# A decoder block on one core: the wait count of one PSUM eviction raised by one

## The chip, the cores and the metric

The program runs on one core of a Trainium2 chip. The metric is the device time of one execution in microseconds (us). The program has five instruction streams: TensorE (PE in the profile, its weight loads PEld), VectorE (DVE), ScalarE (ACT), GpSimd (POOL) and SyncE (SP), which issues the DMAs. Each stream runs in its own order and waits on counting semaphores.

## The reference, cut to what matters

16 batches of 128 x 128 numbers go through 4 layers of cross-attention with a feed-forward part, then through a second block (self-attention with 16 heads plus a mixture of 8 experts), which the change doesn't touch.

```python
for i in range(L):                       # L = 4; D = 128, 16 heads of 64
    q = einsum('bfd,dnh->bfnh', norm(x), Wq[i]) * 64 ** -0.5
    k = einsum('btd,dnh->btnh', ctx, Wk[i])
    v = einsum('btd,dnh->btnh', ctx, Wv[i])
    qs_bias = (relu(dist[..., None] @ Wth[i] + bth[i]) @ Wto[i] + bto[i])[..., 0]   # 32 hidden
    w = softmax(einsum('btnh,bfnh->bnft', k, q) + mask + qs_bias[:, None])
    x = x + einsum('bfnh,nhd->bfd', einsum('bnft,btnh->bfnh', w, v), Wo[i])
    x = x + relu(norm(x) @ Wf1[i] + bf1[i]) @ Wf2[i] + bf2[i]
```

## The kernel before

An item is one batch in one layer. The 64 items (4 layers x 16 batches) are numbered 4g + i, with g the group of four and i = 0 to 3. All engines walk the same steps, t = -1 to 65; the order inside a step is written out by hand. Step t computes the scores and the softmax of item t (`cur`), finishes the attention of item t-1 (`prev`), does the feed-forward of item t-2 (`old`), and prepares k, v and q of item t+1 (`nxt`). Along with that ScalarE computes the relus of the bias of the next group (`relus`, L751), VectorE adds them up in PSUM as bias terms (`terms`, L917), and GpSimd does 8 of the 32 terms by itself. The last group of items has no next group, so steps 60 to 63 have no relus and no bias terms. How many relus and terms stand where in a step depends on t mod 4 (`Z_PLAN`, `TERM_PLAN`): VectorE has one term between inverse(1) and score quad 2 in steps with t mod 4 = 0, 1 or 2, and two where t mod 4 = 3.

The 16 heads are worked in four quads c = 0 to 3, or two octets of 8 heads. For quad c:

- TensorE writes the logits of an octet (L485); VectorE adds the bias, negates and finds the maxima (`score_quad`, L964, `nmax`).
- ScalarE takes four exponentials with their sums (`exps(c)`, L768); VectorE inverts the sums (`inverse(c)`, L972); GpSimd scales the quad (L1368, `normed`).
- TensorE transposes it (`turn(c)`, L495); `keep_turned(c)` copies it into probT: even quads on ScalarE (L775), odd ones on VectorE (L1006).
- `apply(t, octet)` (L509) is 16 matmuls of v and probT into the PSUM bank O, and adds one to `pv_done`; ScalarE copies O to oT (`keep_o`, L780), and TensorE's output projection (L630) reads oT.

v of an item is made in two halves of 512 columns, one for each octet of heads: `values(., 0)` into the bank M1, copied by ScalarE at L806, and `values(., 1)` into M0, copied by VectorE at L1073. `v` has two slots, by the item's parity. So the copy of the first half of item t+1 overwrites what `apply(t-1, 0)` reads, and `after(g, i - 1, 2, 0)` is the count that `pv_done` has once that group is done. M1 is also the bank of the output projection, which waits for the v copy.

TensorE's order in step t: turn(2) of t-1, keys(t+1, 0), the transpose of h2 of t-2, scores(t, 0), first feed-forward matmuls of t-2 (L584), turn(3) of t-1, transpose of h, keys(t+1, 1), values(t+1, 0), second feed-forward matmuls (L607), apply(t-1, 1), scores(t, 1), turn(0), values(t+1, 1), output projection of t-1 (L630), turn(1), queries of t+1 (L517), apply(t, 0).

ScalarE's order: keep_turned(2) of t-1, k copy (L797), relus, exps(0), relus, **v copy (L806)**, exps(1), keep_o of t-1's second octet, keep_turned(0), relus, exps(2), relus, q copy (L820), relus, exps(3), keep_o of t's first octet.

VectorE's order: inverse(3) of t-1, terms, h2T copy (L1030), quad 0, hidden activations (L1041), keep_turned(3), hT copy, inverse(0), quad 1, k copy (L1058), second residual (L1063), terms, inverse(1), terms, quad 2, v copy (L1073), quad 3, first residual (L1079, waits for the output projection), inverse(2), keep_turned(1), moments, terms, q copy (L1092), normalisations (L1000), terms.

Of the kernel before, what the change touches and what calls it, by code (L numbers as in the profile page):

```python
# [100 lines left out]
def wait(eng, sem, value):  # L101

    if isinstance(value, int) and value < 1:
        return
    eng.wait_ge(sem, value)
# [12 lines left out]
def after(g, i, per, k=0):  # L118

    return g * (GROUP * per) + (i * per + k + 1)  # L120


def block_program(nc, x, ctx_in, dist, mask, g_xattn, g_ffn, Wq, Wk, Wv, Wo, Wth, bth, Wto, bto,
                  Wf1, bf1, Wf2, bf2, W_qkv, b_qkv, W_gate, b_gate, W_experts, b_experts, out):
    with ExitStack() as stack:
# [3 lines left out]
        def sem(name):  # L129
            return stack.enter_context(nc.semaphore(name))  # L130
# [119 lines left out]
        pv_done, o_kept, wo_done = sem("pv_done"), sem("o_kept"), sem("wo_done")  # L250
# [39 lines left out]
        def there(g, i):  # L290

            return not isinstance(g, int) or 0 <= GROUP * g + i < UNITS
# [447 lines left out]
        def _(act):  # L740
# [13 lines left out]
            def relus(g, i, q):  # L754
                if i == -1:
                    for k in START_Z[q]:
                        relu(0, Z_BEFORE + k)
                elif there(g, GROUP):
                    for k in Z_PLAN[i][q] if i < GROUP else ():
                        relu(g + 1, k)  # L760

            def exps(g, i, c):

                act.wait_ge(scored, after(g, i, 4, c))
                wait(act, pT_done, after(g, i - 1, 4, c))
                wait(act, inv_done, after(g, i - 1, 4, c))
                for m in range(4):
                    last = nc.scalar.activation(prob[:, c, m, :], score[:, c, m, :], ACT.Exp, bias=nmax[:, c, m:m + 1],  # L768
                                                scale=-1.0, accum_out=rsum[:, c, m:m + 1])
                last.then_inc(exp_done, 1)  # L770

            def keep_turned(g, i, c):
                act.wait_ge(pT_done, after(g, i, 4, c))
                wait(act, pv_done, after(g, i - 1, 2, c // 2))
                nc.scalar.activation(probT[:, c, :], T[0][:, :], copy).then_inc(pT_even, 1)  # L775

            def keep_o(g, i, octet):
                act.wait_ge(pv_done, after(g, i, 2, octet))
                wait(act, wo_done, after(g, i - 2, 1))
                nc.scalar.activation(oT[:, i % 2, 4 * octet:4 * octet + 4, :], O[:, :], copy).then_inc(o_kept, 1)  # L780
# [9 lines left out]
            def step(g, i):  # L790
                nxt, cur, prev = there(g, i + 1), there(g, i), there(g, i - 1)
                if prev:
                    keep_turned(g, i - 1, 2)
                if nxt:
                    act.wait_ge(k_done, after(g, i + 1, 2, 0))
                    wait(act, qk_done, after(g, i - 1, 4, 3))
                    nc.scalar.activation(kT[:, (i + 1) % 2, 0:4, :], M0[:, :], copy).then_inc(k_kept[0], 1)  # L797
                relus(g, i, 0)
                if cur:
                    exps(g, i, 0)  # L800
                relus(g, i, 1)
                if nxt:
                    act.wait_ge(v_done, after(g, i + 1, 2, 0))

                    wait(act, pv_done, after(g, i - 1, 2, 0))
                    nc.scalar.activation(v[:, (i + 1) % 2, 0:512], M1[:, :], copy).then_inc(v_kept[0], 1)  # L806
                if cur:
                    exps(g, i, 1)
                if prev:
                    keep_o(g, i - 1, 1)  # L810
                if cur:
                    keep_turned(g, i, 0)
                relus(g, i, 2)
                if cur:
                    exps(g, i, 2)
                relus(g, i, 3)
                if nxt:
                    act.wait_ge(q_done, after(g, i + 1, 2, 0))
                    wait(act, qk_done, after(g, i - 1, 4, 3))
                    nc.scalar.activation(qT[:, (i + 1) % 2, 0:4, :], M0[:, :], copy, scale=HD ** -0.5).then_inc(q_kept[0], 1)  # L820
                relus(g, i, 4)
                if cur:
                    exps(g, i, 3)
                    keep_o(g, i, 0)
# [23 lines left out]
            def f_step(g, i):  # L848
# [34 lines left out]
                if cur:  # L883
                    f_exps(g, i, 3)
                    f_keep(g, i, 0)
                    f_keep(g, i, 1)

            walk_all(act, step, f_step, ahead)


# [624 lines left out]
```

## Time and profile before

| | |
|---|---|
| runs | 1283.48, 1278.88, 1282.51 us; median 1282.51 |
| profiled execution | 1283.48 us |
| its span, first to last instruction | 1281.5 us |
| mean granted TensorE clock | 0.989 of full speed |
| busy share TensorE, VectorE, ScalarE, GpSimd | 92%, 87%, 82%, 56% |

A busy share counts the time in which the engine has an instruction in work. Times in a timeline are from the span's start; the number in brackets at the end of a row is the idle time of the engine before the instruction, and the arrow names what ended it. Matmuls overlap, and their ends are modelled. Instructions that follow each other on ScalarE and VectorE overlap a little in the records.

### The profile page before, as it was taken

The page shows a single profiled execution, that of the slowest core. Times are in us where ns is not written, and L with a number is a line of the kernel's source. Part 1 is how long each engine was busy: PE and PEld are TensorE (multiplying, and loading weights), DVE is VectorE, ACT ScalarE, POOL GpSimd, SP SyncE. Part 2 cuts the span into 40 slices and gives each one's busy share as a digit, 9 for nine tenths or more (in the row PEclk, how much of TensorE's full clock was granted, in tenths as well). Part 3 has the DMA queues.
Part 4 walks back from the last instruction along what each step waited for, and adds up shares of the span by engine and source line. Part 5 has one row for each costly group of instructions (what it writes and reads, how often), then busy time and mean ns, then how long its engine had stood idle before and what let it go on. Part 6 is the DMA issues. An engine that isn't in the chain of part 4 may idle for free. (4 is left out here: it accounts for less than half of the span.)

```text
span 1281.5 us, 36553 instructions
## 1 busy us (share of the span) xinstructions
PE 1185.2 (92%) x11184; PEld 996.9 (78%) x11184; DVE 1118.6 (87%) x4800; ACT 1055.8 (82%) x3353; POOL 718.3 (56%) x828
## 2 busy tenths in 40 slices
PE   1799999999999999999999999999999999799897
PEld 1588888888888888888888888888888888576665
DVE  4989898999898989898989898989899888489996
ACT  4688888888888888888888888888888866388886
POOL 3666666666666666666666666666666634111110
PEclk9899999999999999999999999999999999799999
DMA  6000000011100000021000000110000000000000
GB/s 197 18 2 18 2 18 2 18 31 38 37 18 2 18 3 18 3 67 36 16 4 10 10 10 10 59 45 10 10 3 25 2 3 2 1 10 19 14 13 10
DMA packets 32320, 26.67 MB, mean 21 GB/s; under 512 B 6648, under 2 KB 27008, under 8 KB 32128
## 3 DMA queue, kind: packets, MB, share of 16 engines
q1 hardware_dynamic: 32128, 24.35, 6.5%
q8 instruction: 92, 1.51, 0.5%
q14 instruction: 100, 0.82, 0.2%
HBM read 23.29 MB, written 1.05 MB: 19 GB/s over the span
## 5 line engine op out<-in xcount | busy, mean ns | idle before, releaser
L768 ACT ACTIVATE prob<-score,nmax 128x128 f32<-128x128 f32 x1024 | 396.3, 390 | 82.1 <-DVE nmax L964 82.1
L1368 POOL TENSOR_TENSOR prob<-prob,rinv 128x512 f32<-128x512 f32 x256 | 266.1, 1040 | 318.4 <-DVE rinv L972 312.9
L751 ACT ACTIVATE relu_z<-dist_g,cst_all 128x512 f32<-128x512 f32 x386 | 294.8, 803 | 12.5 <-DMA dist_g<-in_fside_BxSxS 12.5
L917 DVE SCALAR_TENSOR_TENSOR M<-relu_z,cst_all,M 128x512 f32<-128x512 f32 x370 | 278.8, 754 | 6.8 <-ACT relu_z L751 3.2
L964 DVE CUSTOM_DVE_ANT_0 score<-L,bias 128x128 f32<-128x128 f32 x1024 | 233.1, 284 | 3.2 <-PE L L485 2.3
L768 ACT ACTIVATION_READ_ACCUMULATOR prob<-score,nmax 128x1 f32 x1024 | 194.2, 190 | 0.0
L495 PE MATMUL T<-ident,prob 128*128 128x128 f32 x1024 | 161.0, 280 | 1.1 <-POOL prob L1368 1.1
L485 PE MATMUL L<-kT,qT 64*128 64x128 f32 x2048 | 149.1, 285 | 0.8 <-DVE nmax L964 0.7
L630 PEld LDWEIGHTS M<-wo,oT 128*128 128x128 f32 x1024 | 124.2, 192 | 31.2 <-issue 29.1
L1400 POOL TENSOR_TENSOR pool_acc<-pool_acc,clamped 128x512 f32<-128x512 f32 x110 | 140.5, 1277 | 5.4
L485 PEld LDWEIGHTS L<-kT,qT 64*128 64x128 f32 x2048 | 124.7, 188 | 21.2 <-issue 11.6
L509 PE MATMUL O<-probT,v 128*64 128x128 f32 x2048 | 140.1, 279 | 1.2 <-DVE probT L1006 1.0
L517 PE MATMUL M<-ctxT_all,wk 128*128 128x128 f32 x1024 | 138.5, 280 | 0.7 <-ACT ctxT_all L786 0.7
L538 PE MATMUL M<-wv,ctxT_all 128*128 128x512 f32 x256 | 136.9, 617 | 0.0
L517 PE MATMUL M<-hT,wq 128*128 128x128 f32 x1024 | 126.7, 278 | 4.5 <-DVE v L1073 4.5
L495 PEld LDWEIGHTS T<-ident,prob 128*128 128x128 f32 x1024 | 113.0, 141 | 20.6 <-issue 10.8
L517 PEld LDWEIGHTS M<-ctxT_all,wk 128*128 128x128 f32 x1024 | 127.5, 196 | 1.1 <-ACT ctxT_all L786 1.1
L517 PEld LDWEIGHTS M<-hT,wq 128*128 128x128 f32 x1024 | 121.0, 194 | 6.2 <-issue 6.2
L630 PE MATMUL M<-wo,oT 128*128 128x128 f32 x1024 | 125.0, 276 | 0.9 <-ACT oT L780 0.9
L509 PEld LDWEIGHTS O<-probT,v 128*64 128x64 f32 x2048 | 109.2, 137 | 17.3 <-issue 2.3
L775 ACT ACTIVATE probT<-T 128x512 f32<-128x512 f32 x128 | 75.7, 591 | 46.9 <-PE T L495 46.8
L1381 POOL TENSOR_SCALAR clamp_in<-dist_g,cst_all 128x512 f32<-128x512 f32 x126 | 97.0, 769 | 15.9 <-DVE cst_all L904 9.1
(134 smaller groups left out, 2087.7 us busy)
## 6 DMA issues: line engine op xcount, KB each, us to landing
dist_g<-in_fside_BxSxS SPq DMA_DIRECT2D x16, 256.0 KB, 2.9
mask_g<-in_mask_Bx1x1xS_ff SPq DMA_DIRECT2D x16, 256.0 KB, 3.2
wk<-in_L_xattn_Wk SPq DMA_DIRECT2D x4, 512.0 KB, 3.6
wv<-in_L_xattn_Wv SPq DMA_DIRECT2D x4, 512.0 KB, 3.5
wq<-in_L_xattn_Wq SPq DMA_DIRECT2D x4, 512.0 KB, 3.4
wo<-in_L_xattn_Wo SPq DMA_DIRECT2D x4, 512.0 KB, 4.3
wf<-in_L_xattn_Wf SPq DMA_DIRECT2D x8, 256.0 KB, 2.9
xr<-in_x SPq DMA_DIRECT2D x16, 64.0 KB, 1.9
```

Source lines behind the costliest of these rows:

```text
L485: last = mm(L[r][:, m * P:(m + 1) * P], qT[64 * r:64 * r + 64, s, j, :], kT[64 * r:64 * r + 64, s, j, :], start=True, stop=True)
L495: last = nc.tensor.transpose(T[c % 2][:, m * P:(m + 1) * P], prob[:, c, m, :], ident[:, :])
L509: last = mm(O[64 * r:64 * r + 64, m * P:(m + 1) * P], v[:, i % 2, n * HD:(n + 1) * HD], probT[:, 2 * octet + r, m * P:(m + 1) * P], start= ...
L517: last = mm(dst[:, m * P:(m + 1) * P], w[:, j * P:(j + 1) * P], src, start=True, stop=True)
L538: mm((M0 if a else M1)[:, :], ctxT_of(g, i), wv[:, a * 512:(a + 1) * 512], start=True, stop=True).then_inc(v_done, 1)
L630: last = mm(M1[:, 0:P], oT[:, (i - 1) % 2, j, :], wo[:, j, :], start=j == 0, stop=j == PAIRS - 1)
L751: nc.scalar.activation(relu_z[:, z_slot(g, k), :], dist_g[:, :, :], ACT.Relu, bias=cst(g, C_BTH + k), scale=cst(g, C_WTH + k)).then_inc(z_ ...
L768: last = nc.scalar.activation(prob[:, c, m, :], score[:, c, m, :], ACT.Exp, bias=nmax[:, c, m:m + 1], scale=-1.0, accum_out=rsum[:, c, m:m ...
L917: vec.scalar_tensor_tensor(out=bias_acc[:, :], in0=relu_z[:, z_slot(g, k), :], scalar=weight, in1=bias_acc[:, :], op0=ALU.mult, op1=ALU.ad ...
L964: last = vec.tensor_tensor_reduce(out=score[:, c, m, :], in0=L[c % 2][:, m * P:(m + 1) * P], in1=bias[:, i % GROUP, :], scale=-1.0, scalar ...
L1368: gp.tensor_tensor(prob[:, c, :, :], prob[:, c, :, :], rinv[:, c, :].rearrange("p (m o) -> p m o", o=1).broadcast_to([P, 4, P]), ALU.mult) ...
L1400: gp.tensor_tensor(pool_acc[:, :, :], so_far[:, :, :], clamped[:, k % 2, :].rearrange("p (b t) -> p b t", b=GROUP), ALU.add).then_inc(pool ...
```

## The change

The v copy of ScalarE (L806) waits for one more count of `pv_done`: for the end of apply(t-1, 1), where it waited for that of apply(t-1, 0).

```diff
                 if nxt:
                     act.wait_ge(v_done, after(g, i + 1, 2, 0))
-
-                    wait(act, pv_done, after(g, i - 1, 2, 0))
+                    wait(act, pv_done, after(g, i - 1, 2, 1))
                     nc.scalar.activation(v[:, (i + 1) % 2, 0:512], M1[:, :], copy).then_inc(v_kept[0], 1)
                 if cur:
                     exps(g, i, 1)
```

`after(g, i, per, k)` is `g * (GROUP * per) + (i * per + k + 1)`, and `wait` leaves out a wait for a count below 1. Nothing else differs.

## Rows read from the trace of the kernel before

**Rows 1.** The page, busy us by engine (share of the span), instructions

```profile
PE 1185.2 (92%) x11184; PEld 996.9 (78%) x11184; DVE 1118.6 (87%) x4800; ACT 1055.8 (82%) x3353; POOL 718.3 (56%) x828
```

**Rows 2.** Instructions of line L806; then groups by line: count, busy, mean, idle before

```profile
L806 ACT ACTIVATE v<-M x64: 569/575/597, 36.5 to 1067.8; 128x512 f32<-128x512 f32 x64
...
L584 PE MATMUL M<-h2T,wf 128*128 128x128 f32 x512 | 75.1, 291 | 31.0 <-DVE h2T L1030 31.0
```

**Rows 3.** Timeline of ScalarE in step 28: start us, us, engine, line, operation

```profile
511.15 0.58 ACT L806 ACTIVATE v<-M 128x512 f32<-128x512 f32 x1
...
511.63 0.39 ACT L768 ACTIVATE prob<-score,nmax 128x128 f32<-128x128 f32 x1
...
513.08 0.19 ACT L768 ACTIVATION_READ_ACCUMULATOR prob<-score,nmax 128x1 f32 x1
...
513.17 0.58 ACT L780 ACTIVATE oT<-O 128x512 f32<-128x512 f32 x1
...
514.50 0.60 ACT L775 ACTIVATE probT<-T 128x512 f32<-128x512 f32 x1 [0.75 <-PE T L495]
...
516.41 0.39 ACT L768 ACTIVATE prob<-score,nmax 128x128 f32<-128x128 f32 x1
```

**Rows 4.** Timeline of TensorE (PE) and its weight loads (PEld) in step 28

```profile
511.69 1.09 PE L509 MATMUL O<-probT,v 128*64 128x128 f32 x16
...
514.73 0.19 PEld L630 LDWEIGHTS M<-wo,oT 128*128 128x128 f32 x1 [0.24 <-issue]
...
515.16 1.75 PEld L630 LDWEIGHTS M<-wo,oT 128*128 128x128 f32 x15 [0.24 <-issue]
...
517.27 0.86 PEld L517 LDWEIGHTS M<-hT,wq 128*128 128x128 f32 x7
```

**Rows 5.** Timeline of step 28: TensorE's L584, then VectorE

```profile
507.37 1.16 PE L584 MATMUL M<-h2T,wf 128*128 128x128 f32 x8 [0.54 <-DVE h2T L1030]
...
513.61 0.17 DVE L972 RECIPROCAL rinv<-rsum 128x4 f32<-128x4 f32 x1
...
515.36 0.69 DVE L1073 COPY v<-M 128x512 f32<-128x512 f32 x1
...
518.08 0.18 DVE L972 RECIPROCAL rinv<-rsum 128x4 f32<-128x4 f32 x1 [0.64 <-ACT prob L768]
```

**Rows 6.** Timeline of step 27: ScalarE, TensorE and VectorE, engine by engine

```profile
494.73 0.57 ACT L806 ACTIVATE v<-M 128x512 f32<-128x512 f32 x1
...
495.28 1.09 PE L509 MATMUL O<-probT,v 128*64 128x128 f32 x16
...
496.65 0.19 ACT L768 ACTIVATION_READ_ACCUMULATOR prob<-score,nmax 128x1 f32 x1
...
497.13 0.17 DVE L972 RECIPROCAL rinv<-rsum 128x4 f32<-128x4 f32 x1
...
499.55 0.08 DVE L964 DVE_READ_ACCUMULATOR2_ANT nmax<- 128x1 f32 x1
...
500.00 0.39 ACT L768 ACTIVATE prob<-score,nmax 128x128 f32<-128x128 f32 x1
```

**Rows 7.** Timeline of step 61 and the start of 62, engine by engine

```profile
1052.20 0.60 ACT L806 ACTIVATE v<-M 128x512 f32<-128x512 f32 x1 [0.73 <-PE M L538]
...
1052.98 1.09 PE L509 MATMUL O<-probT,v 128*64 128x128 f32 x16
...
1058.44 0.29 DVE L1079 TENSOR_TENSOR x_all<-M,x_all 128x128 f32<-128x128 f32 x1 [0.25 <-PE M L630]
...
1063.65 0.29 DVE L1030 COPY h2T<-T 128x128 f32<-128x128 f32 x1
...
1064.26 1.16 PE L584 MATMUL M<-h2T,wf 128*128 128x128 f32 x8
```

**Rows 8.** Windows: us, busy PE, PEld, DVE, ACT, POOL, granted clock, DMA share, GB/s

```profile
85.37:1020.08 934.71, 904.73 (x8552) 778.64 (x8551) 843.46 (x3608) 805.27 (x2567) 616.59 (x685) 1.00 0.06 19
...
1120.00:1281.50 161.50, 141.98 (x1501) 104.67 (x1499) 139.80 (x621) 135.52 (x430) 21.08 (x41) 0.99 0.05 13
```

## The prediction

> **What bounds the kernel now.** I read the page first for the shares, then the list of groups for the one line that the change touches, then the timeline of single steps, engine by engine, and last one window with the clock. TensorE is busy for 92% of the span, VectorE 87%, ScalarE 82% [rows 1]. No engine is full, and the shares can't say what a late ScalarE costs. So the question is which engine each wait of a step ends on. The copy of v (L806) is executed 64 times at a mean 0.58 us, from 36.5 to 1067.8 us [rows 2]: about one per 16.4 us. The steps repeat closely: the copy starts at 494.73 and next at 511.15 [rows 3, 6], 16.42 us apart.
>
> Inside a step three waits matter. (1) TensorE's first feed-forward group (L584) waits for VectorE's copy of h2T, 0.54 us in step 28 [rows 5] and 31.0 us in sum before L584 [rows 2]. TensorE, dense elsewhere, starts each step when VectorE lets it. (2) VectorE waits before inverse(2) for ScalarE's exponentials, 0.64 us [rows 5]. (3) ScalarE waits 0.75 us before its copy of probT (keep_turned(0)) for TensorE [rows 3]. So the bound is a loop through three engines: h2T copy (VectorE), L584 and the groups behind it up to the apply (TensorE), v copy and exps (ScalarE), inverse(2) (VectorE), and from there VectorE's own work to the next h2T copy. An engine at 82% stands in this loop.
>
> **The change, part by part.** No instruction is added, removed or resized: one wait count rises by one. Before, the v copy waited for apply(t-1, 0), long past; now it waits for apply(t-1, 1), the 16 matmuls at L509 that TensorE issues behind values(t+1, 0) and the second feed-forward matmuls. Deadlock is not at issue, as nothing ahead of that group on TensorE needs the copy. There is no DMA in it.
>
> *How late is the new releaser?* In step 28 the copy starts at 511.15; the apply group starts at 511.69 and takes 1.09, so it ends at 512.78 [rows 3, 4]. With some 0.03 us from release to start, the copy starts 1.66 us later. In step 27: 495.28 + 1.09 + 0.03 against 494.73, 1.67 us [rows 6].
>
> *What is queued behind the copy on ScalarE, and who waits for it.* In order: exps(1), keep_o, keep_turned(0), relus, exps(2). All are issued in order, so exps(1) moves by 1.66. I follow it down three ways.
>
> ScalarE itself: keep_o moves from 513.17 to 514.83. It lasts 0.58, but the next instruction starts about 0.48 after such a copy (511.15 to 511.63) [rows 3], so keep_turned(0) can start at 515.31 instead of 514.50: +0.81. The old 0.75 wait, with the 0.1 of overlap, takes up the rest. The turn that it waited for is not delayed: on TensorE it stands behind apply and scores, which need nothing of the v copy. Relus and exps(2) follow: exps(2) goes from 516.41 to 517.22, +0.8.
>
> VectorE: the exps(1) sums end at 513.08 + 0.19 = 513.27 [rows 3], inverse(1) starts at 513.61 [rows 5]: 0.34 of slack, of which the semaphore takes 0.04. So inverse(1) moves by 1.66 - 0.30 = 1.36 in step 28; in step 27 (sums at 496.84, inverse at 497.13 [rows 6]) by 1.67 - 0.25 = 1.42. Behind it, in VectorE's order, stand the bias terms, score quads 2 and 3, the other half of v and the residual. Its next waits are that for wo and the 0.64 before inverse(2), where it would have to wait anyway. The 0.64 alone brings 1.36 down to 0.72, less than the 0.81 by which ScalarE releases it. Inverse(2) thus moves by 0.8.
>
> TensorE: the output projection (L630) needs keep_o, now ending at 513.17 + 1.66 + 0.58 = 515.41. Its first weight load was at 514.73, the other fifteen start at 515.16 [rows 4] with 0.112 of pitch. Restarted at 515.44, sixteen loads end at 517.23 instead of 516.84: +0.39. The queries wait for VectorE's half of v: 515.36 + 0.69 + 1.36 = 517.41 [rows 5], under 517.27 + 0.39 = 517.66 [rows 4]. So TensorE's own delay is 0.39, and it vanishes in a longer wait at L584.
>
> *Does 0.8 stay?* From inverse(2) VectorE works almost without a gap to h2T, and L584 waits for h2T [rows 5]; the apply group follows L584 densely. The next v copy is therefore 0.8 later than before plus its own 1.66, and all slacks are found as they were. The loss adds up step by step.
>
> *Steps with t mod 4 = 3.* These have two bias terms ahead of quad 2. The quad's last maximum ends at 499.55 + 0.08 = 499.63, exps(2) starts at 500.00 [rows 6]: only 0.37 of room, less 0.04. VectorE's 1.42 gives exps(2) +1.09, more than ScalarE's own 0.8. Inverse(2) moves by 1.09.
>
> *Sum over the full steps, t = 2 to 59.* 15 of them have t mod 4 = 3, 43 don't: 43 x 0.80 + 15 x 1.09 = 34.4 + 16.4 = 50.8 us.
>
> *Steps 60 to 62* have no relus and bias terms. The copy goes from 1052.20 to 1052.98 + 1.09 + 0.03 = 1054.10, +1.90. VectorE takes 1.90 and recovers the 0.25 that it waited ahead of the residual; h2T ends at 1063.94, L584 starts at 1064.26 [rows 7], 0.32 later. 1.90 - 0.25 - 0.32 = 1.33, say 1.35, three times: 4.0 us. Bounds: nothing (TensorE leads there) and 1.90 each, 0 to 5.7.
>
> Steps -1 and 0 have no apply behind them. In step 1 there is no feed-forward of an older item, so TensorE reaches the apply sooner; I set nothing, at most 0.8. The second part of the program (from about 1120 us) has no such copy and only shifts.
>
> *Total:* 50.8 + 4.0 = 54.8 us. The profiled execution took 1283.48, its span 1281.5, so 2.0 lie around it; it becomes 1338.3. The median of the runs is 1282.51, 1.0 less: 1337.5.
>
> A rule speaks for less. TensorE has the highest busy share, 92% [rows 1], and followed alone it loses 0.39 a step: 61 x 0.39 = 24 us. The Trainium skill ("Perfetto Trace Analysis", Identifying the Most-Contended Engine) says to take the engine with the highest occupancy as the one to optimise first, with weight loads as TensorE's measure; read so, a late ScalarE costs only what reaches TensorE, and the time would be near 1307. The trace speaks against it: TensorE's wait at L584 ends on VectorE.
>
> **The rivals.**
> A. *TensorE sets the pace*, as just said: +24 us, 1307. For it: 92%, and dense groups for most of the step. Against: the wait of 0.54 at L584, which is there at the start of nearly every step.
> B. *Nothing is recovered on ScalarE or VectorE.* If VectorE's 1.36 to 1.42 go through, because the waits for wo and exps move with it, it costs 58 x 1.38 + 4 = 84, 1367; if all of 1.66 goes through, 58 x 1.66 + 6 = 102, 1385. Against: the waits of 0.75 and 0.64 end on things that are not moved as far.
> C. *No slower: the copy was never free to go earlier, or the wait is met.* One mechanism, the apply ending before the copy's turn. It decides from apply end <= copy start, that is if TensorE came 1.66 us earlier or ScalarE later. Against: 512.78 against 511.15. Even if slack later in the loop took all of the delay the time would be 1282.5. Faster than before would need durations to shrink, since every start is the latest of its conditions and one of them was moved back; the 64 copies lie near one duration and give no sign of it.
> D. *The clock falls.* TensorE would idle about 0.9 us more per step, its busy share in the loop going from 904.73 / 934.71 = 0.97 [rows 8] to about 0.92. In the last 161.5 us it is busy for 142.0, 0.88, and the granted clock is 0.99 [rows 8]. So I expect full clock, 2.4 GHz; if the lower level, 1.2 GHz, held for a tenth of the loop, the 90 us of TensorE's work there would at most double: up to 90 us more, near 1425. The Trainium skill ("TensorE: Matmul & The Clock Gate", Part 1) says the default is the throttled state and activity releases it; read against this change, more waiting means less activity, and the time would go to D's; the row at 0.88 speaks against it.
>
> **How the numbers follow.** Main case 0.78, A 0.08, B 0.08, D 0.02, C 0.04 (same 0.03, faster 0.01). Predicted: 1337.5. The main case's own range comes from its terms: full steps 43 x 0.7 to 0.9 and 15 x 0.8 to 1.2 (the 0.04 of releases, the 0.1 of overlap and modelled ends of matmuls), 42 to 57, with 0 to 5.7 at the end and 0 to 0.8 for step 1: +42 to +63, 1325 to 1346. Adding part of A and B gives 1318 to 1356 for 8 in 10. Half a per cent, 6 us, is about what this measurement tells from no change; slower than that 0.96, within it 0.03, faster 0.01.
>
> **What would show it.** The v copy with an idle time of about 1.6 us before it, ended by TensorE L509, in 61 steps. ScalarE's wait before probT L775 gone. VectorE idle about 1.4 us before inverse(1), which is new, and about 0.3 left of the 0.64 before inverse(2). v copies some 16.4 + 0.8 = 17.2 us apart, and 16.42 + 1.09 = 17.5 from a step with t mod 4 = 3 to the next. TensorE's wait before L584 or the h2T transpose larger. Clock at 1.00 in the loop, durations unchanged. The forecast is wrong if VectorE's stall is recovered by waits that I took as fixed (A's side), or if a slack further on, such as GpSimd's normalisation of quad 1 ahead of turn(1), or a relu that a bias term waits for, is used up by ScalarE's delay and adds its own (B's side).

## The result, and the profile after

The changed kernel takes 1340.58 us in the median of 4 runs (1339.73 to 1343.92), the kernel before 1282.8 (1278.88 to 1283.48): a ratio of 1.0461, 95% interval 1.0434 to 1.049. Forecast were 1337.5, within 1318 to 1356. The profiled execution has a span of 1339.6 us, 58.1 more than before. As no instruction was added, L964, L972, L1030, L1073 and L1079 of before are L963, L971, L1029, L1072 and L1078 here, one line up; L806 is L805.

The first view is the page: busy us of each engine, share, instructions.

```profile
PE 1208.2 (90%) x11184; PEld 991.7 (74%) x11184; DVE 1113.0 (83%) x4800; ACT 1058.4 (79%) x3353; POOL 719.8 (54%) x828
```

Work is what it was (ScalarE 1058.4 against 1055.8 [rows 1]); all shares fell together, which is what a longer wait in a loop looks like. The list of waits says where: engine, line, who ended it, us in sum, times, longest.

```profile
DVE rinv L971 <- ACT prob L768: 118.7, 109, 2.9
ACT v L805 <- PE O L509: 104.0, 61, 3.0
...
PEld M L630 <- ACT oT L780: 66.6, 63, 1.1
...
PE M L584 <- DVE h2T L1029: 31.1, 61, 0.9
```

The v copy waits for the apply group 61 times, 104.0 us. VectorE's wait for the sums grew by 80 us, from 38.6 to 118.7. TensorE's wait at L584 is 31.1 us, against 31.0 [rows 2]: the loop closes there as before. The groups by line show the wait that vanished on ScalarE, before probT:

```profile
L775 ACT ACTIVATE probT<-T 128x512 f32<-128x512 f32 x128 | 75.2, 588 | 1.7 <-PE T L495 1.7
```

It was 46.8 us. VectorE's wait for the output projection before the first residual shrank too, from 15.6 to 4.0 us. Now step 28 on ScalarE, to be laid beside [rows 3]:

```profile
539.04 0.60 ACT L805 ACTIVATE v<-M 128x512 f32<-128x512 f32 x1 [1.64 <-PE O L509]
539.54 0.39 ACT L768 ACTIVATE prob<-score,nmax 128x128 f32<-128x128 f32 x1
...
540.98 0.19 ACT L768 ACTIVATION_READ_ACCUMULATOR prob<-score,nmax 128x1 f32 x1
541.08 0.58 ACT L780 ACTIVATE oT<-O 128x512 f32<-128x512 f32 x1
541.55 0.58 ACT L775 ACTIVATE probT<-T 128x512 f32<-128x512 f32 x1
...
543.45 0.40 ACT L768 ACTIVATE prob<-score,nmax 128x128 f32<-128x128 f32 x1
```

and on TensorE [rows 4, 5], the matmuls first, then the weight loads:

```profile
533.52 1.16 PE L584 MATMUL M<-h2T,wf 128*128 128x128 f32 x8 [0.54 <-DVE h2T L1029]
...
537.84 1.09 PE L509 MATMUL O<-probT,v 128*64 128x128 f32 x16
...
541.71 1.86 PEld L630 LDWEIGHTS M<-wo,oT 128*128 128x128 f32 x16 [1.06 <-ACT oT L780]
```

and on VectorE [rows 5]:

```profile
541.21 0.18 DVE L971 RECIPROCAL rinv<-rsum 128x4 f32<-128x4 f32 x1 [1.35 <-ACT prob L768]
...
544.24 0.29 DVE L1078 TENSOR_TENSOR x_all<-M,x_all 128x128 f32<-128x128 f32 x1
...
545.12 0.18 DVE L971 RECIPROCAL rinv<-rsum 128x4 f32<-128x4 f32 x1 [0.60 <-ACT prob L768]
```

From L584's start to the v copy it was 511.15 - 507.37 = 3.78 us and is 539.04 - 533.52 = 5.52: 1.74 later. From the copy to inverse(2) it was 518.08 - 511.15 = 6.93 and is 545.12 - 539.04 = 6.08, 0.85 shorter. The difference, 0.89, is what the step costs.

In step 27, t mod 4 = 3, exps(2) and inverse(2) look different. First ScalarE, at the start of exps(2), then VectorE, with inverse(1) and inverse(2):

```profile
526.14 0.40 ACT L768 ACTIVATE prob<-score,nmax 128x128 f32<-128x128 f32 x1 [0.15 <-DVE nmax L963]
...
523.65 0.18 DVE L971 RECIPROCAL rinv<-rsum 128x4 f32<-128x4 f32 x1 [1.43 <-ACT prob L768]
...
527.83 0.18 DVE L971 RECIPROCAL rinv<-rsum 128x4 f32<-128x4 f32 x1
```

exps(2) now waits for VectorE's quad 2, which it did not before, and VectorE comes to inverse(2) with no wait of note.

L584 marks each step. Here are its starts in step 2 and in step 60, between which the 58 full steps lie, in the kernel before and, in the second fence, in the changed one:

```profile
81.58 1.16 PE L584 MATMUL M<-h2T,wf 128*128 128x128 f32 x8 [0.48 <-DVE h2T L1030]
...
1033.06 1.16 PE L584 MATMUL M<-h2T,wf 128*128 128x128 f32 x8 [0.89 <-DVE h2T L1030]
```

```profile
82.80 1.16 PE L584 MATMUL M<-h2T,wf 128*128 128x128 f32 x8 [0.48 <-DVE h2T L1029]
...
1089.73 1.16 PE L584 MATMUL M<-h2T,wf 128*128 128x128 f32 x8 [0.89 <-DVE h2T L1029]
```

Up to step 2, L584 comes 1.22 us late. That is the clock, not the wait. In step 0, where the v copy still has no apply group to wait for, the scores (16 matmuls at L485) started at 55.81 in the kernel before and took 1.16 us; in the changed kernel they started at 55.66 and took 2.08. The windows over them, before and changed (us, busy us of the engines with their numbers of instructions, granted clock, DMA share, GB/s), have the granted clock at 1.00 (2.4 GHz) and 0.50 (1.2 GHz). Just before, from 53.00 to 54.20, it was 0.50 in both kernels, and TensorE then idled 0.74 us ahead of the scores in the kernel before and 1.42 in the changed one.

```profile
55.80:57.00 1.20, 1.19 (x17) 1.07 (x18) 1.20 (x2) 1.20 (x7) 1.20 (x2) 1.00 0.02 7
```

```profile
55.60:57.70 2.10, 2.04 (x17) 1.81 (x17) 2.06 (x5) 1.70 (x9) 2.10 (x3) 0.50 0.01 4
```

In the full steps (1089.73 - 1033.06) - (82.80 - 81.58) = 55.45 us were lost. Taken step by step, the start of L584 moves by 0.87 to 0.90 in each of the 43 steps with t mod 4 = 0, 1 or 2, and by 1.14 to 1.16 in the 15 others. Steps 60 to 62 add 3.33 (0.49, 1.31 and 1.53). Behind them, in the turn from one part of the program to the other, 2 us come back by the clock; the windows are before, then changed:

```profile
1100.00:1123.00 23.00, 17.66 (x97) 13.81 (x97) 13.69 (x58) 8.58 (x28) 2.77 (x6) 0.65 0.00 1
```

```profile
1160.00:1181.00 21.00, 15.72 (x97) 11.47 (x96) 13.74 (x58) 8.60 (x28) 2.77 (x6) 0.79 0.00 1
```

The same 97 matmuls and 58 instructions of VectorE take 2 us less at a granted clock of 0.79 instead of 0.65, means of a stretch at both levels. Nothing that the change touches runs in this stretch, so I put these 2 us down to the clock.

### The profile page after: what moved, and what is told of

The parts are those of the page before. It is cut to its first block and busy times, and to the rows that moved or that the text cites. A ratio compares the mean times of both kernels' runs of the same rounds, so it can differ in the third digit from the quotient of the medians.

```text
span 1339.6 us, 36553 instructions
## 1 busy us (share of the span) xinstructions
PE 1208.2 (90%) x11184; PEld 991.7 (74%) x11184; DVE 1113.0 (83%) x4800; ACT 1058.4 (79%) x3353; POOL 719.8 (54%) x828
## 5 line engine op out<-in xcount | busy, mean ns | idle before, releaser
L963 DVE CUSTOM_DVE_ANT_0 score<-L,bias 128x128 f32<-128x128 f32 x1024 | 232.7, 283 | 2.0 <-PE L L485 0.9
L630 PEld LDWEIGHTS M<-wo,oT 128*128 128x128 f32 x1024 | 119.1, 191 | 66.7 <-ACT oT L780 66.6
L485 PE MATMUL L<-kT,qT 64*128 64x128 f32 x2048 | 149.7, 286 | 1.4 <-DVE nmax L963 1.4
L630 PE MATMUL M<-wo,oT 128*128 128x128 f32 x1024 | 131.3, 281 | 15.0 <-ACT oT L780 15.0
L971 DVE RECIPROCAL rinv<-rsum 128x4 f32<-128x4 f32 x256 | 44.3, 173 | 120.1 <-ACT prob L768 118.7
L485 PEld LDWEIGHTS L<-kT,qT 64*128 64x128 f32 x2048 | 125.1, 188 | 21.6 <-issue 10.8
L805 ACT ACTIVATE v<-M 128x512 f32<-128x512 f32 x64 | 38.3, 598 | 107.8 <-PE O L509 104.0
```

The costliest lines, as they stand in the source:

```text
L485: last = mm(L[r][:, m * P:(m + 1) * P], qT[64 * r:64 * r + 64, s, j, :], kT[64 * r:64 * r + 64, s, j, :], start=True, stop=True)
L630: last = mm(M1[:, 0:P], oT[:, (i - 1) % 2, j, :], wo[:, j, :], start=j == 0, stop=j == PAIRS - 1)
L963: last = vec.tensor_tensor_reduce(out=score[:, c, m, :], in0=L[c % 2][:, m * P:(m + 1) * P], in1=bias[:, i % GROUP, :], scale=-1.0, scalar ...
```

## The experiments

Eight kernels were timed, each against the kernel before on the same chip. Theory L is that of the prediction: one loop over three engines. Each step's cost below is the move of L584 from step to step against the kernel before (median over the full steps), for t mod 4 = 0, 1, 2 and for 3:

| kernel | us, median | ratio (95%) | step, t mod 4 = 0-2 | t mod 4 = 3 |
|---|---|---|---|---|
| changed | 1340.58 | 1.0461 (1.0434-1.049) | +0.89 | +1.15 |
| swap_wait | 1282.49 | 0.9997 (0.9975-1.0019) | +0.01 | +0.02 |
| later_wait | 1413.77 | 1.1014 (1.0971-1.1058) | +2.03 | +2.30 |
| relus_behind_late | 1319.2 | 1.0274 (1.0234-1.0314) | +0.37 | +1.16 |
| fill_late | 1338.81 | 1.0448 (1.043-1.0467) | +0.89 | +1.15 |
| terms_ahead_late | 1337.65 | 1.0432 (1.041-1.0455) | +0.89 | +0.89 |
| both_late | 1288.49 | 1.0056 (1.0038-1.0074) | -0.08 | +0.36 |
| relus_behind | 1250.92 | 0.9749 (0.9713-0.9786) | -0.57 | -0.31 |
| fill | 1251.36 | 0.9762 (0.9744-0.978) | -0.58 | -0.32 |

**swap_wait: the copy just as late, but behind exps(1).**

```diff
+                if cur:
+                    exps(g, i, 1)
                 if nxt:
                     act.wait_ge(v_done, after(g, i + 1, 2, 0))
                     wait(act, pv_done, after(g, i - 1, 2, 1))
                     nc.scalar.activation(v[:, (i + 1) % 2, 0:512], M1[:, :], copy).then_inc(v_kept[0], 1)
-                if cur:
-                    exps(g, i, 1)
```

> The raised wait stays, but the copy of v stands behind exps(1) in ScalarE's order instead of ahead of it. Theory L (the loop: the loss comes only from what is queued behind the copy, first exps(1)): exps(1) starts at its old place, the copy at about the end of the apply group, keep_o about 0.2 us later than before the change, which ScalarE's old wait of 0.75 us takes up. Time near that of the kernel before, 1283 us (1280 to 1290). Rival V (the late copy itself costs, through the bank M1 and TensorE's output projection and queries): about 1340 us stays.

1282.49 us, a ratio of 0.9997: the whole loss is gone, with the raised wait in place. The timeline of ScalarE in step 28 (the copy is L807 here):

```profile
513.48 0.19 ACT L768 ACTIVATION_READ_ACCUMULATOR prob<-score,nmax 128x1 f32 x1
513.57 0.58 ACT L807 ACTIVATE v<-M 128x512 f32<-128x512 f32 x1
514.05 0.58 ACT L780 ACTIVATE oT<-O 128x512 f32<-128x512 f32 x1
515.09 0.60 ACT L775 ACTIVATE probT<-T 128x512 f32<-128x512 f32 x1 [0.46 <-PE T L495]
```

The copy starts behind the exponentials without any idle time, and 0.46 of the 0.75 us of ScalarE's wait is left. L584 of this step starts at 507.95, so the copy is 5.62 us behind it, no earlier than in the changed kernel (5.52). Rival V is out: nothing needed v earlier. What cost time was exps(1), and what follows it, standing behind the copy.

**later_wait: a wait that ends 1.09 us later still.**

```diff
                     wait(act, pv_done, after(g, i - 1, 2, 1))
+                    if cur:
+                        act.wait_ge(qk_done, after(g, i, 4, 3))
                     nc.scalar.activation(v[:, (i + 1) % 2, 0:512], M1[:, :], copy).then_inc(v_kept[0], 1)
```

> The changed kernel, with the copy of v waiting in addition for the scores of octet 1 (L485, the group behind the apply), whose end is 1.09 us later. Theory L: the slack of the step (ScalarE's 0.86) is used up already, so all of 1.09 passes on in 61 steps: 1340.6 + 66 = 1407 us. Rival H (a fixed share, about half of any wait, is absorbed, as 0.89 of 1.74): + 61 x 0.56 = 34, 1375 us. Rival A: keep_o's further 1.09 passes to the output projection in full too, + 66, so this run does not test A.

1413.77 us. In step 28 L584 starts at 530.13 and the copy at 536.79, 6.66 behind it, where it was 5.52:

```profile
536.79 0.60 ACT L807 ACTIVATE v<-M 128x512 f32<-128x512 f32 x1 [2.65 <-PE L L485]
```

Rival H, the fixed share, is out: a further 1.14 us of wait costs 1.14 or 1.15 a step, in the median of either kind of step. The slack is an amount, 0.85 us, and once it is used up the rest is paid in full. The run does not tell the legs of the loop apart, as each of them is late by the same further amount. The total is 7 above the expectation: the copies of steps 0 and 1, before which ScalarE does not idle in the changed kernel, now wait 2.70 and 1.07 us (L584 of step 2 is 5.20 us late, against 1.22), and each full step pays 1.14, not 1.09.

**relus_behind_late and terms_ahead_late: the two legs, one at a time.** Both start from the changed kernel.

```diff
-                relus(g, i, 2)
                 if cur:
                     exps(g, i, 2)
+                relus(g, i, 2)
```

> The changed kernel, with the third batch of relus moved behind exps(2) in ScalarE's order. Theory L says that ScalarE's leg (keep_turned(0), relus, exps(2)) sets inverse(2) in steps with t mod 4 = 0, 1, 2: exps(2) then starts when VectorE's quad 2 is done, about 0.54 us earlier, and 43 steps cost 0.35 instead of 0.89 us; steps with t mod 4 = 3 stay at 1.15, since VectorE's leg sets them. 1340.6 - 43 x 0.54 = 1317 us (1312 to 1324). Rival A (TensorE sets the pace and a step loses by keep_o's delay of the output projection): no change, 1340 us.

```diff
-TERM_PLAN = plan([[0, 2, 1, 1, 1], [1, 2, 1, 1, 1], [1, 2, 1, 1, 1], [1, 2, 2, 1, 1]])
+TERM_PLAN = plan([[0, 3, 0, 1, 1], [1, 3, 0, 1, 1], [1, 3, 0, 1, 1], [1, 3, 1, 1, 1]])
```

> The changed kernel, with one bias term of each step moved on VectorE from behind inverse(1) to ahead of it, into the 1.4 us in which VectorE waits there. Theory L: quad 2 comes 0.67 us earlier; in steps with t mod 4 = 0, 1, 2 ScalarE's leg sets inverse(2) and nothing changes (0.89 a step), in those with t mod 4 = 3, where VectorE's leg set it, 1.15 becomes 0.89: 15 x 0.26 = 3.9 us less, 1337 us (1333 to 1340), and the trace shows it step by step. Rival D (VectorE's stall at inverse(1) is what each step pays): 0.67 us less in each of 58 steps, 1302 us.

They came out as a pair: the relus moved 0.89 to 0.37 and left 1.15 nearly alone (1.16); the term left 0.89 alone and moved 1.15 to 0.89. So ScalarE's leg (keep_turned(0), relus, exps(2)) sets the steps with t mod 4 = 0, 1, 2, and VectorE's leg (inverse(1), terms, quad 2) the others. With the relus moved, 0.37 is VectorE's leg as well; it only looks like TensorE's own 0.39, for exps(2) of step 28 waits for quad 2:

```profile
532.05 0.40 ACT L768 ACTIVATE prob<-score,nmax 128x128 f32<-128x128 f32 x1 [0.78 <-DVE nmax L963]
```

By time alone, terms_ahead_late (1337.65) can't be told from the changed kernel; its verdict is the step table. Rival D is out with it: VectorE's stall at inverse(1) was cut from 1.4 to about 0.6 us and 43 steps gained nothing.

**fill and fill_late: is the 0.75 us real?**

```diff
+                relus(g, i, 2)
                 if cur:
                     keep_turned(g, i, 0)
-                relus(g, i, 2)
```

> The kernel before, with the third batch of relus moved ahead of keep_turned(0) in ScalarE's order, into the 0.75 us in which ScalarE waits for TensorE. Theory L: the two relus end where that wait ended or 0.6 later, exps(2) starts about 0.86 us earlier and VectorE's wait before inverse(2) closes, as in relus_behind; 1252 us (1248 to 1258). This says whether the 0.75 us is time that a step can really be given back. Rival A (TensorE sets the pace in the kernel before): 1283 us.

> The changed kernel, with the same move as in fill. Theory L: the wait of 0.75 us is gone there, the relus only change places with a copy, and exps(2) starts when it did: 1340 us (1336 to 1344). Rival R (the relus' place itself is worth 30 us, whatever the wait): about 1310 us.

The edit shown starts from the kernel before, and fill_late is the same move from the changed one. It is worth 30 us in the kernel before and nothing in the changed one (1338.81; every step at 0.89 and 1.15). The groups of fill show ScalarE's wait for TensorE gone and TensorE's wait at L584 down from 31.0 us:

```profile
L584 PE MATMUL M<-h2T,wf 128*128 128x128 f32 x512 | 74.4, 288 | 13.9 <-DVE h2T L1030 10.2
L775 ACT ACTIVATE probT<-T 128x512 f32<-128x512 f32 x128 | 75.1, 586 | 3.0 <-PE T L495 3.0
```

The changed kernel had spent this idle time on its wait; that is the part of the 1.74 us that it did not pay.

**relus_behind: the other way to an earlier exps(2), from the kernel before** (the diff of relus_behind_late).

> The kernel before, with the same move of the relus. Theory L: VectorE's wait of 0.64 us before inverse(2) (0.39 where t mod 4 = 3) closes, and with it TensorE's wait of about 0.5 us at L584: 43 x 0.5 + 15 x 0.33 = 26 us less, 1257 us (1253 to 1268); more can't be had, as TensorE is dense otherwise. Rival A: nothing of ScalarE reaches TensorE in the kernel before, 1283 us.

1250.92 us, 0.9749 of the kernel before, and 6 us below the expectation. A step gains 0.57 where 0.5 was expected. VectorE's wait for the sums shrinks from 38.6 to 4.6 us, and TensorE's wait at L584 from 31.0 to 14.3:

```profile
L584 PE MATMUL M<-h2T,wf 128*128 128x128 f32 x512 | 74.1, 288 | 14.3 <-DVE h2T L1030 10.4
L972 DVE RECIPROCAL rinv<-rsum 128x4 f32<-128x4 f32 x256 | 43.9, 171 | 6.0 <-ACT prob L768 4.6
```

This beats both kernels, and fill does as well; they use up the same slack by two ways and can't be told apart. Rival A is out for the kernel before: moving ScalarE's work moved the end.

**both_late: an expectation that missed.** The changed kernel with both moves.

> The changed kernel, with both moves: the term ahead of inverse(1) and the third relus behind exps(2). Theory L: with both legs shortened exps(2) starts about 0.65 us earlier than in relus_behind_late, a step costs 0.36 - 0.65 = -0.3 us against the kernel before, and -0.3 x 58 + 3 gives about 1269 us (1262 to 1280): faster than the kernel before, with the raised wait in place. If a third leg not seen yet holds (TensorE's own 0.39 through keep_o and the output projection), the time stays near 1283 + 61 x 0.39 = 1306 us at the least.

1288.49 us, above the expected 1262 to 1280 and below the 1306 that TensorE's leg alone would hold. A step costs -0.08, and 0.36 where t mod 4 = 3; -0.3 was expected of both. Step 28 on TensorE and then on VectorE:

```profile
516.65 2.05 PE L630 MATMUL M<-wo,oT 128*128 128x128 f32 x16 [0.23 <-ACT oT L780]
518.54 0.60 PE L495 MATMUL T<-ident,prob 128*128 128x128 f32 x4
...
516.15 0.18 DVE L971 RECIPROCAL rinv<-rsum 128x4 f32<-128x4 f32 x1 [0.56 <-ACT prob L768]
...
518.74 0.29 DVE L1078 TENSOR_TENSOR x_all<-M,x_all 128x128 f32<-128x128 f32 x1
518.95 0.18 DVE L971 RECIPROCAL rinv<-rsum 128x4 f32<-128x4 f32 x1
519.18 0.69 DVE L1005 COPY probT<-T 128x512 f32<-128x512 f32 x1
```

The expectation went by ScalarE and VectorE, and here TensorE's own leg, the late output projection, meets VectorE as well. The residual (L1078) starts 0.04 us behind the end of the output projection, 516.65 + 2.05 = 518.70. Turn(1), next on TensorE, ends at 518.54 + 0.60 = 519.14, and VectorE's copy of it (L1005) starts 0.04 later: 0.23 behind inverse(2), where it followed in 0.10 in the changed kernel. From inverse(2) to the next L584 it is 5.78 us in the median of these steps, against 5.63 to 5.64 in the kernel before, the changed kernel and relus_behind_late: 0.15 of the 0.22 by which a step missed. At inverse(2) itself two things meet: ScalarE's sums end 0.03 us before it, as in the other kernels with a wait there, and the residual starts 0.21 us before it, the closest that the two stand in any run. Which of them sets it can't be said. Where t mod 4 = 3 one term, 0.67 us, still stands ahead of quad 2, and exps(2) waits for the quad:

```profile
501.08 0.40 ACT L768 ACTIVATE prob<-score,nmax 128x128 f32<-128x128 f32 x1 [0.77 <-DVE nmax L963]
```

No run moves the output projection alone; that it holds here is read from the timeline.

## Why the prediction was right

The forecast was 54.8 us more; it became 57.8 in the median and 58.1 in the span. The path was right, and so was the slack on the legs that set a step; one term was sized too small, one sign came in another place than forecast, and some misses offset each other.

- *How late the copy starts*: 1.66 forecast, 1.74 measured. The apply's modelled end is 537.84 + 1.09 = 538.93, the copy starts 0.11 later, not 0.03. The last section has more on this lag.
- *ScalarE's leg*: +0.81 for exps(2), measured +0.89 for the step. The difference is the 0.08 above. Shown by relus_behind_late and by fill_late.
- *VectorE's leg where t mod 4 = 3*: +1.09 forecast, +1.15 measured, again mostly the later start. Shown by terms_ahead_late.
- *Sum over the full steps*: 50.8 forecast, 55.45 measured. This is the mis-sized term, by 4.7 us: 43 steps times 0.09 and 15 times 0.06, nearly all of it the 0.08 of release time. A tenth of a microsecond in a term with a factor of 58 is worth more than the 3.33 of steps 60 to 62.
- *TensorE's own leg*: 0.39 forecast for the output projection, to vanish in a longer wait at L584 (or, by the signs, before the h2T transpose). In step 28 the projection moved from 515.16 - 507.37 = 7.79 us behind L584 to 541.71 - 533.52 = 8.19, by 0.40. It did vanish, and rival A's 1307 did not come, but the wait at L584 is not longer (31.1 us against 31.0): TensorE idles earlier in the step. Its wait for oT before L630 grew from 0.9 to 15.0 us, and that of the weight loads for the h2T transpose (L565) from 10.8 to 20.3. In the kernel before, TensorE has the highest share; the Trainium skill ("Perfetto Trace Analysis", Optimization Strategy) says to look for the gaps on the busiest engine and what blocks it there. Read that way the trace agrees: the gap at L584 ends on VectorE, and VectorE's on ScalarE.
- *VectorE's recovery*: "about 0.3 left of the 0.64 before inverse(2)" missed; 0.60 was left. Between inverse(1) and the residual VectorE took 517.15 - 513.61 = 3.54 us before and 544.24 - 541.21 = 3.03 after. It regained 0.51, not the 0.25 that the record of idle time showed. Of this, 0.34 lie before the residual: idle time of 0.25 and an overlap of 0.09 with the instruction ahead of it. Another 0.12 lie before VectorE's v copy, which now follows quad 2 at once. It had no price here, since ScalarE's leg decides.
- *Steps 60 to 62*: 4.0 forecast, 3.33 measured; 1.35 was forecast for each, and step 60 cost only 0.49.
- *Step 1 and the start*: 0 to 0.8 forecast, 1.22 measured at step 2, and this is the clock in step 0, as shown above. The raised wait can have added at most 0.1 us: the v copy of step 1 is the first that it applies to; exps(2) of step 0 was 1.20 late already (60.73 against 59.53), that v copy was no later (71.12 against 69.92), and ScalarE had no idle time of note before it. With the same raised wait relus_behind_late has 0.20 at step 2 and terms_ahead_late 1.57.
- *Luck*: 4.7 us too little in the full steps stand against 0.7 too much in steps 60 to 62. Of the clock, 1.2 us at the start and -2 behind the steps, nothing was forecast. So the total is nearer than its largest term.
- *The clock*: 1.00 in the full steps (2.4 GHz), as forecast; D did not come. TensorE was busy there for 928.76 of 989.03 us, 0.94, where about 0.92 was forecast.

The window behind the last point (columns as in [rows 8]):

```profile
88.32:1077.35 989.03, 928.76 (x8552) 776.34 (x8554) 837.95 (x3606) 807.73 (x2567) 617.82 (x686) 1.00 0.06 18
```

- *The range*: the main case's own, 1325 to 1346, held the time; the wider one was not needed.

## What to carry to other kernels

Where several engines run fixed orders in a periodic step, price a later wait by what stands behind the waiting instruction in its queue, and follow every leg from there to the point where they meet again; the step pays the longest leg less the slack on it, and slack is an amount, not a share. Then ask whether the waiting instruction can stand behind the work that doesn't need it: here that made the raised wait free. Idle time that an innocent wait uses up can also be used for work, which was worth 2.5% here.

## What the runs showed of the hardware that was not expected

ScalarE's copy out of PSUM took 575 ns in the median when it did not wait and 597 ns when it did (L806 before [rows 2], L805 after), and the instruction behind it started 0.50 instead of 0.48 us later.

The v copy of the changed kernel started 0.11 us behind the profile's modelled end of the apply group (537.84 + 1.09 and 539.04). The 0.03 of the forecast holds elsewhere: in the kernel before, ScalarE's copy of the turned quad started 0.03 us behind the modelled end of its turn (513.81 + 0.66 and 514.50), and VectorE's first residual 0.04 behind that of the output projection. The late wait is the second that stands before the v copy; in later_wait, where it is the third, the copy started 0.15 us behind the modelled end of the scores (535.48 + 1.16 and 536.79). That each further wait costs some 0.05 us would fit this, but no run shows it alone.
